# Ternary weight codes by rounding and sign passes, k and v by transposing DMAs, seven weight blocks a slot

**Profiler page.** The page is one execution under the profiler, slowest core; times in us unless marked ns, Lnnn a source line. Parts: engine busy times, 40 slices in busy tenths (PEclk is TensorE's granted clock), DMA queues, the critical chain, the costliest instruction groups (busy, mean ns, idle before and its releaser), DMA issues.

```text
span 2773.3 us, 76893 instructions; the slowest of 8 cores (2755.0 to 2773.3 us)
## 1 busy us (share of the span) xinstructions
PE 2493.7 (90%) x29398; PEld 1438.6 (52%) x29398; DVE 1906.5 (69%) x3163; ACT 1240.2 (45%) x1748; POOL 844.3 (30%) x766
## 2 busy tenths in 40 slices
PE   5888989888898988898647999999999999999998
PEld 3566666666666666565423344444444444444443
DVE  2467678777778778888856866666666666666664
ACT  3666677666667667666322222222222222222221
POOL 3355456555556555555325600000000000000000
PEclk8999999999999999999768999999999999999999
DMA  9443444454444344443535223322232223223222
GB/s 174 125 116 90 125 121 125 129 141 112 128 133 134 107 141 115 136 117 94 179 129 129 46 77 82 75 80 73 73 54 76 76 76 81 77 76 73 54 62 69
DMA packets 283235, 282.96 MB, mean 102 GB/s; under 512 B 211328, under 2 KB 231936, under 8 KB 282368
## 3 DMA queue, kind: packets, MB, share of 16 engines
q1 hardware_dynamic: 278992, 262.25, 34.0%
q0 software_dynamic: 3888, 15.80, 3.5%
HBM read 197.31 MB, written 46.14 MB: 88 GB/s over the span
## 4 chain that ended last, share of the span: by engine, by line
PE 80%; DVE 9%; issue 7%; DMA 1%; ACT 1%; DVEq 1%; POOL 0%; POOLq 0%; ACTq 0%; SPq 0%
PE Fp L1116 15%; PE Fp L1109 15%; PE Fp L1123 12%; PE Gp L798 8%; PE Fp L976 5%; PE Gp L828 5%; PE Gp L941 4%; PE Gp L815 3%; PE Gp L870 2%; PE Fp L984 2%; PE Gp L1123 2%; DVE x1t L1357 1%; PE Fp L1014 1%; PE Fp L1003 1%; DVE Sb L1314 1%
## 5 line engine op out<-in xcount | busy, mean ns | idle before, releaser
L1828 ACT ACTIVATE sil<-Fp,xsc 128x512 f32<-128x512 f32 x256 | 175.5, 686 | 827.9 <-PE Fp L1109 807.0
L1109 PE MATMUL Fp<-wg,xqfm 128*128 128x512 fp8e4 x2048 | 487.7, 381 | 20.2 <-DMA xqfm<-xq 19.2
L1116 PE MATMUL Fp<-wu,xqfm 128*128 128x512 fp8e4 x2048 | 487.4, 381 | 11.8 <-DVE h L1477 11.8
L780 POOL TENSOR_TENSOR lnvo<-lnvo,mhalf 128x1 f32<-128x1 f32 x32 | 18.0, 564 | 1181.4 <-DVE lnvo L1564 1181.4
L1477 DVE SCALAR_TENSOR_TENSOR h<-Fp,xsc,sil 128x512 f32<-128x512 f32 x256 | 191.7, 749 | 235.6 <-PE Fp L1116 223.2
L1109 PEld LDWEIGHTS Fp<-wg,xqfm 128*128 128x128 bf16 x2048 | 201.2, 98 | 265.6 <-issue 26.7
L1116 PEld LDWEIGHTS Fp<-wu,xqfm 128*128 128x128 bf16 x2048 | 200.9, 98 | 256.7 <-issue 17.8
L798 PE MATMUL Gp<-xfm,wqkvT 128*128 128x256 bf16 x2048 | 250.9, 277 | 41.8 <-ACT qkvs L1670 27.0
L798 PEld LDWEIGHTS Gp<-xfm,wqkvT 128*128 128x128 bf16 x2048 | 193.5, 99 | 72.8 <-issue 44.9
L1263 DVE CAST NY<-Fp 128x512 bf16<-128x512 f32 x192 | 132.2, 688 | 100.9 <-PE Fp L984 100.8
L1811 ACT ACTIVATE h<-h,mgc,hsc 128x1024 f32<-128x1024 f32 x128 | 149.8, 1230 | 114.6 <-DVE hsc L1491 114.6
(11 more groups left out here) (194 smaller groups left out, 4527.9 us busy)
## 6 DMA issues: line engine op xcount, KB each, us to landing
wblk<-w SPq DMA_DIRECT2D x192, 512.0 KB, 4.6
x1t<-x SPq DMA_DIRECT2D x32, 512.0 KB, 5.5
x1s<-x1t SPq DMA_DIRECT2D x32, 512.0 KB, 2.9
x1g<-x1s SPq DMA_DIRECT2D x32, 512.0 KB, 3.8
ot<-x1s SPq DMA_DIRECT2D x32, 512.0 KB, 4.0
out<-ot SPq DMA_DIRECT2D x32, 512.0 KB, 2.8
w8s<-w8o SPq DMA_DIRECT2D x96, 128.0 KB, 3.7
xfm<-xT POOLq DMA_DIRECT2D x15, 512.0 KB, 6.8
```

Of the source, the lines that this page charges most:

```text
L1109: r = e.matmul(psg, lhsT=xqfm[:, xb + ic * 128: xb + (ic + 1) * 128], rhs=wg8[:, ic * INNER + cc * 512: ic * INNER + (cc + 1) * 512], star ...
L1116: r = e.matmul(psu, lhsT=xqfm[:, xb + ic * 128: xb + (ic + 1) * 128], rhs=wu8[:, ic * INNER + cc * 512: ic * INNER + (cc + 1) * 512], star ...
L1828: e.activation(out=sil[:, (cc % 2) * 512:(cc % 2) * 512 + 512], in_=psg, func=AF.Silu, scale=xsc[:, 4 + 2 * (t % 2):5 + 2 * (t % 2)]).then ...
```

**Old kernel.**

| what | value |
|---|---|
| median of 3 runs | 2780.65 us (2770.73 to 2853.39) |
| profiled execution | 2774.81 us |
| its span, slowest core | 2773.3 us (cores 2755.0 to 2773.3) |
| PE busy | 2493.7 us (90%) |
| DVE busy | 1906.5 us (69%) |
| ACT busy | 1240.2 us (45%) |
| POOL busy | 844.3 us (30%) |
| granted TensorE clock, by core | 0.960 to 0.971 |

**Reference program.**

```python
mixed = hidden_states @ W_qkv.T
y = causal depthwise conv of mixed, kernel 4
mixed = silu(y); q, k, v = split(mixed)             # 8 key heads, 16 value heads of 64
# per token: Sst *= exp(g); delta = (v - Sst.k) * beta; Sst += k (x) delta; o = Sst.q
x = layernorm(x + (rmsnorm(o * silu(z)) @ W_out.T))

scale = 1.0 / clip(mean(abs(w)), 1e-5)              # one scale for each of w_gate, w_up, w_down
wq = clip(round(w * scale), -1, 1) / scale          # ternary codes
xq = clip(round(x * 127 / max|x|), -128, 127) ...   # activations, by row
x = layernorm(x + bitlinear(silu(bitlinear(x, w_gate)) * bitlinear(x, w_up), w_down))
```

**Change tried.**

- Codes: before, ScalarE computed w*scale + MAGIC, and VectorE subtracted MAGIC and capped at 1 (to bf16), then capped at -1 (to the 8-bit code). Now VectorE computes w*scale + MAGIC in place, one place ahead, and ScalarE takes the sign of the result minus MAGIC straight into the 8-bit code, one place behind.
- k and v: the transposes of TensorE and the copies of ScalarE are gone. For every pair of tiles one DMA transposes k (128x1024) and two transpose v (128x2048), issued in the odd slots on SyncE's queue. GpSimd's two products of k are each split in two, to read the new layout.
- Places: seven a slot instead of six and five; the last block falls in slot 26.
- Two units fewer a slot alternate between the PSUM banks.

```diff
@@ -231,8 +233,8 @@
     NY = sA("NY", [128, 2048], BF16)
     Nt = sA("Nt", [128, 1024], BF16)
     NtL = sA("NtL", [128, 1024], BF16)
-    ktm = sA("ktm", [128, 512], BF16)
-    vtm = sA("vtm", [128, 1024], BF16)
+    ktm = sA("ktm", [128, 1024], BF16)
+    vtm = sA("vtm", [128, 2048], BF16)
     KL = sA("KL", [128, 1024], BF16)
     KB = sA("KB", [128, 1024], BF16)
     Pn = sA("Pn", [128, 1024], BF16)
...
@@ -323,9 +324,7 @@
         return [0, 1] if t == -1 else [t + 2] if 0 <= t < NTT - 2 else []
 
     def place(t, i):
-        if t < 26:
-            return (t + 1) * 6 + i
-        return 162 + (t - 26) * 5 + i if i < 5 else None
+        return (t + 1) * 7 + i
 
     def blocks(t, i, lag, kind):
         k = place(t, i)
...
@@ -334,18 +333,18 @@
         return [(k - lag, WLIST[k - lag][1])]
 
     def tile_of(k):
-        return k // 6 - 1 if k < 162 else (k - 162) // 5 + 26
+        return k // 7 - 1
 
     def tot_at(t):
         return [m for m in range(3) if t == tile_of(WLIST.index(("abs", 32 * m + 31))) + 1]
 
     def unit_order(t):
         seq = [("qkv", t, 0), ("E", t + 1, 0), ("E", t + 1, 1)] + [("tot", m, 0) for m in tot_at(t)] + [
-               ("conv", t, 0), ("kvk", t + 1, 0), ("qkv", t, 1), ("ba", t, 0)] + [("z", tau, 0) for tau in z_tiles(t)] + [
+               ("conv", t, 0), ("qkv", t, 1), ("ba", t, 0)] + [("z", tau, 0) for tau in z_tiles(t)] + [
                ("qkv", t, 2), ("conv", t, 1), ("QK", t + 1, 0), ("QK", t + 1, 1), ("conv", t, 2)] + [
                ("z", tau, 1) for tau in z_tiles(t)] + [
                ("qkv", t, 3), ("OUT", t - 1, 0), ("NT", t + 1, 0), ("OUT", t - 1, 1),
-               ("st", t, 0), ("conv", t, 3), ("kvv", t + 1, 0)]
+               ("st", t, 0), ("conv", t, 3)]
         ok = {"qkv": has_item, "conv": has_item, "ba": has_ba, "st": has_ba, "tot": lambda m: True}
         return [u for u in seq if (ok[u[0]](u[1]) if u[0] in ok else has_tile(u[1]))]
 
...
@@ -407,6 +406,14 @@
 
     def head(buf, p, b, base=0):
         return buf[rows(b), base + p * 64: base + (p + 1) * 64]
+
+    def khead(buf, p, b):
+        h, blk, r = p // 8, (p // 2) % 4, p % 2
+        return buf[rows(b), (blk * 4 + h * 2 + r) * 64:(blk * 4 + h * 2 + r + 1) * 64]
+
+    def vtok(tau, p, b):
+        o = (p // 2) * 256 + (tau % 2) * 128 + (p % 2) * 64
+        return vtm[rows(b), o:o + 64]
 
     def heads(ap, n):
         return ap.rearrange("p (h c) -> p h c", h=n)
...
@@ -457,7 +464,7 @@
             return
         for j in range(0 if k == 0 else k + 3, k + 4):
             sync_load(e, j)
-        for _, n in blocks(t, i, 3, ("tern",)):
+        for _, n in blocks(t, i, 2, ("tern",)):
             m, r = divmod(n, 32)
             e.wait_ge(s_w8, n + 1)
             e.dma_start(out=w8_d[m, :, r * 1024:(r + 1) * 1024], in_=w8o[n % 3][:]).then_inc(s_w8s[n % 3], 16)
...
@@ -477,6 +484,29 @@
         for c in (2 * i, 2 * i + 1):
             e.dma_start(out=(wg8 if m == 0 else wu8)[:, c * 4096:(c + 1) * 4096],
                         in_=w8_d[m, :, c * 4096:(c + 1) * 4096]).then_inc(s_w8l[m], 16)
+
+    def sync_k(e, t):
+        g = (t + 1) // 2
+        if t % 2 == 0 or not 0 <= g < NG:
+            return
+        for k in (0, 1):
+            wait_emptied(e, ("conv", 2 * g - 3, k))
+        e.wait_ge(s_kb, 2 * g)
+        o = (g % 2) * 4096
+        e.dma_start(out=ktm[:].rearrange("p (i c) -> p i c", i=8), in_=qkvs[:, o + 1024:o + 2048],
+                    transpose=True).then_inc(s_ktm, 16)
+
+    def sync_v(e, t):
+        g = (t + 1) // 2
+        if t % 2 == 0 or not 0 <= g < NG:
+            return
+        for u in ((2 * g - 3, 2), (2 * g - 3, 3), (2 * g - 2, 0), (2 * g - 2, 1)):
+            wait_emptied(e, ("conv",) + u)
+        e.wait_ge(s_pw, 4 * g)
+        o = (g % 2) * 4096 + 2048
+        for i in range(2):
+            e.dma_start(out=vtm[:, i * 1024:(i + 1) * 1024].rearrange("p (i c) -> p i c", i=8),
+                        in_=qkvs[:, o + i * 1024:o + (i + 1) * 1024], transpose=True).then_inc(s_vtm, 16)
 
     def sync_slot(e, t):
         if t == -1:
...
@@ -489,24 +519,27 @@
             e.dma_start(out=x1_d[p * 128:(p + 1) * 128, :],
                         in_=x1t[:, (p % 2) * 1024:(p % 2 + 1) * 1024]).then_inc(s_x1s[p % 2], 16)
         sync_w(e, t, 1)
+        sync_w(e, t, 2)
         p = t - 1
         if has_tile(p):
             e.wait_ge(s_hn, p + 1)
             if p >= 1:
                 wait_filled(e, ("OUT", p - 1, 1))
             e.dma_start(out=hnfm[:].rearrange("p (i c) -> p i c", i=8), in_=hn[:], transpose=True).then_inc(s_hnf, 16)
-        sync_w(e, t, 2)
+        sync_k(e, t)
+        sync_w(e, t, 3)
         if has_tile(t):
             if t >= 2:
                 e.wait_ge(s_x1s[t % 2], 16 * (t // 2))
             e.dma_start(out=x1t[:, (t % 2) * 1024:(t % 2 + 1) * 1024],
                         in_=x_d[t * 128:(t + 1) * 128, :]).then_inc(s_xr[t % 2], 16)
         sync_codes(e, t, 1)
-        sync_w(e, t, 3)
+        sync_w(e, t, 4)
         sync_codes(e, t, 2)
-        sync_w(e, t, 4)
+        sync_w(e, t, 5)
         sync_codes(e, t, 3)
-        sync_w(e, t, 5)
+        sync_v(e, t)
+        sync_w(e, t, 6)
 
     def sync_phase1(e):
         sync_setup(e)
...
@@ -678,17 +712,22 @@
             pool_xload(e, t // 2 + 2)
         pool_gate(e, t - 1)
         if has_tile(t):
-            wait_emptied(e, ("kvk", t, 0))
+            e.wait_ge(s_ktm, 16 * (t // 2 + 1))
             e.wait_ge(s_ex, t // 2 + 1)
-            kv = heads(ktm[:], 8).unsqueeze(2).broadcast_to([128, 8, 2, 64])
-            lam = tt16(EX, t, 0, 96).rearrange("p (j r) -> p j r", r=2).unsqueeze(3).broadcast_to([128, 8, 2, 64])
-            wbv = tt16(wb, t, 0, 32).rearrange("p (j r) -> p j r", r=2).unsqueeze(3).broadcast_to([128, 8, 2, 64])
-            e.tensor_tensor(out=KL[:].rearrange("p (j r c) -> p j r c", j=8, r=2), in0=kv, in1=lam,
-                            op=ALU.mult).then_inc(s_kl, 1)
+            kv = ktm[:].rearrange("p (b a h c) -> p a b h c", b=4, a=2, h=2)[:, t % 2]
+            kv = kv.unsqueeze(3).broadcast_to([128, 4, 2, 2, 64])
+            lam = tt16(EX, t, 0, 96).rearrange("p (h b r) -> p b h r", h=2, b=4).unsqueeze(4).broadcast_to([128, 4, 2, 2, 64])
+            wbv = tt16(wb, t, 0, 32).rearrange("p (h b r) -> p b h r", h=2, b=4).unsqueeze(4).broadcast_to([128, 4, 2, 2, 64])
+            for h in range(2):
+                r = e.tensor_tensor(out=KL[:].rearrange("p (b h r c) -> p h b r c", b=4, h=2, r=2)[:, h], in0=kv[:, :, h],
+                                    in1=lam[:, :, h], op=ALU.mult)
+            r.then_inc(s_kl, 1)
             e.wait_ge(s_ku, 2 * t)
             e.wait_ge(s_wb, t // 2 + 1)
-            e.tensor_tensor(out=KB[:].rearrange("p (j r c) -> p j r c", j=8, r=2), in0=kv, in1=wbv,
-                            op=ALU.mult).then_inc(s_kb, 1)
+            for h in range(2):
+                r = e.tensor_tensor(out=KB[:].rearrange("p (b h r c) -> p h b r c", b=4, h=2, r=2)[:, h], in0=kv[:, :, h],
+                                    in1=wbv[:, :, h], op=ALU.mult)
+            r.then_inc(s_kb, 1)
             e.wait_ge(s_sf, 2 * t)
             e.tensor_tensor(out=heads(Sf[:], 8), in0=heads(Sf[:], 8),
                             in1=gam(t, 0).unsqueeze(2).broadcast_to([128, 8, 64]), op=ALU.mult).then_inc(s_sg, 1)
...
@@ -870,29 +909,6 @@
         e.matmul(gbank(u), lhsT=TG[:], rhs=gtri[:, h * 512:(h + 1) * 512], start=True,
                  stop=True).then_inc(filled(u), 1)
 
-    def u_kvk(e, tau):
-        u = ("kvk", tau, 0)
-        if u not in unit_at:
-            return
-        wait_bank_free(e, u)
-        for t, k in ((2 * (tau // 2) - 3, 0), (2 * (tau // 2) - 3, 1)):
-            wait_emptied(e, ("conv", t, k))
-        for m in range(4):
-            r = e.transpose(gbank_bf(u)[:, m * 128:(m + 1) * 128], in_=qkv_ch(tau, 4 + m), identity=identB[:])
-        r.then_inc(filled(u), 1)
-
-    def u_kvv(e, tau):
-        u = ("kvv", tau, 0)
-        if u not in unit_at:
-            return
-        wait_bank_free(e, u)
-        g2 = 2 * (tau // 2)
-        for t, k in ((g2 - 3, 2), (g2 - 3, 3), (g2 - 2, 0), (g2 - 2, 1)):
-            wait_emptied(e, ("conv", t, k))
-        for m in range(8):
-            r = e.transpose(gbank_bf(u)[:, m * 128:(m + 1) * 128], in_=qkv_ch(tau, 8 + m), identity=identB[:])
-        r.then_inc(filled(u), 1)
-
     def u_QK(e, tau, hf):
         u = ("QK", tau, hf)
         if u not in unit_at:
...
@@ -1220,18 +1234,12 @@
             e.tensor_scalar(out=w, in0=w, scalar1=nwcol[:, 0:1], scalar2=None, op0=ALU.mult).then_inc(s_wov, 1)
 
     def v_cap(e, t, i):
-        for k, n in blocks(t, i, 2, ("tern",)):
-            e.wait_ge(s_wmn, n + 1)
-            if n >= 3:
-                e.wait_ge(s_w8s[n % 3], 16 * (n // 3))
-            e.tensor_scalar(out=w8o[n % 3][:], in0=wcap[n % 2][:], scalar1=-1.0, scalar2=None, op0=ALU.max,
-                            saturate=False).then_inc(s_w8, 1)
```

(89 more changed lines are left out.)

**Predicted.** TensorE was taken to bound the first phase's middle, VectorE its last slots. Gains of 30 (transposes), 22 (slots 27 to 31) and 6 us (slots 20 to 26), 58 in all, from about 2775 gave 2717 us, range 2685 to 2755.

**After the run.** The edit cost 0.73% of the run time.

The changed kernel took 2797.53 us (median of 6 executions, 2787.39 to 2892.42) against 2776.65 us for the kernel before on the same chip: a ratio of 1.0073 (95% interval 1.0053 to 1.0094). It is slower by 0.7%, about 20 us, where 2717 us had been forecast with a range of 2685 to 2755.

What follows compares the result with a forecast made beforehand.

Steps and rivals of the forecast that it cites:

- seven places instead of six add a block's work to the early slots, hidden there by the copies that went: First phase, early slots: the added block's work was charged no time, as ScalarE loses its two copies a tile.
- a code block costs one pass like the activations' 907 ns: VectorE's code work: one f32 to f32 pass instead of 775 + 711 ns, about 0.6 us less a block.
- 6 us more in slots 20 to 26, where codes alone are left: Slots 20 to 26, holding only code blocks: a further gain of 6 us.
- the end: Slots 27 to 31, VectorE-bound: all block work goes, 7.4 us a slot, counted as 4.5 us, 22 us in all.
- the transposes: TensorE loses k's and v's transposes, about 1.3 us a tile; taken as 1.1 us over 27 slots, 30 us.
- charged with nothing at 4.7 us each: Transposing DMAs land in 4.7 us each, issued most of a slot ahead on queues about half busy: no cost.
- The other side as it was named: DMAs or SyncE's wait hold up one queue, or sign-pass table loads: 3 us a slot, near 2815 us; slower 0.05.

**Why the prediction was wrong.**

**The main cause.** The change is slower because it works on seven weight blocks a slot, above all because of where the added place was put, and not because of its new passes or its DMAs as such. With the old places (six a slot, then five) and everything else of the change kept, the kernel took 2743.57 us, 0.9897 of the kernel before; with the seven places it took 2797.53 us, 1.0073 of it. By the ratios the seven places cost about 49 us. Some 33 us of that is one pass: VectorE's wide rounding pass of the slot's first place, place 0, which stands behind round 2 of the solve and runs while GpSimd makes its products of k, the state and the decay matrix back to back. There it took up to 5.22 us instead of its median of 0.75 us. Cut to one column in place, with all waits kept, it let the kernel run in 2763.32 us (0.9954), about 33 us less; the pass's ordinary 0.75 us went with it. By stretches, the seven places cost 37.1 us in slots 6 to 19, 23.2 us in slots 20 to 25 and 6.9 us before slot 1, and gave back 8.0 us in slots 1 to 5 and 11.9 us in slots 26 to 31. Why the kernel loses time before slot 1 was not traced.

**Step that failed first: "seven places instead of six add a block's work to the early slots, hidden there by the copies that went".** This counted the extra place as ScalarE's and VectorE's busy time and asked only whether they had room. It did not ask what stands behind the place in VectorE's order and who works beside it. Behind it stands the update of NY for round 3, with no slack: TensorE idled 3.56 us for it, and the granted clock was 0.53 for the 6 us after that. The even slots from 6 to 19 took 45.1 us instead of 39.7 us, the odd ones 41.1 instead of 42.2 us: 29.1 us more over the fourteen slots. With six and five places all else equal, even and odd slots took 40.8 and 40.6 us.

**Step mis-sized: "a code block costs one pass like the activations' 907 ns".** The mean was 1378 ns (132.3 us for 96). The median was 0.75 us, and 71 of the 96 passes were under the estimate; 14 took 1.46 to 2.12 us and 11 took 4.7 to 5.2 us. With the old places the mean was 897 ns, and the estimate would have held. The kernel before held the warning, in the longest of its passes from f32 to bf16 (min/median/max in ns):

```profile
L1233 DVE TENSOR_SCALAR wcap<-wblk x96: 675/685/2611, 373.1 to 1436.9; 128x1024 bf16<-128x1024 f32 x96
```

Each of its code passes over 1.1 us began while GpSimd was in a product and ended about 0.55 us behind that product's end.

**Step with the wrong sign: "6 us more in slots 20 to 26, where codes alone are left".** Slots 20 to 25 took 267.7 us instead of 252.4 us. This is a second effect of seven places, and it did not go with the long pass (266.8 us with that pass cut to one column), but it went with the old places (244.5 us). In the trace of the changed kernel ScalarE's sign pass waits there for the stores of earlier codes, 13.2 us over three waits of up to 6.0 us (22.1 us over six with the pass cut to one column, none with the old places), because the stores stand on one queue behind the store of x1 and there are only three buffers. That this queue is the cause of the 15 us is read from the waits and not shown: with the rounding pass moved behind the normalization of hn these waits fell to 6.7 us, and the stretch still took 270.3 us. More buffers, or the stores ahead of x1, were not tried.

**Right in sign, somewhat large: the end.** Slots 27 to 31 without weight blocks were to give 22 us. Slots 26 to 31 took 231.5 us instead of 249.8 us, 18.3 us less, 17 us of it in the last five. About 5 us of the 17 came with the old places too.

**Right in sign, too large in size here: the transposes.** 30 us were forecast from taking k's and v's transposes off TensorE. (The forecast took 1.3 us a tile for them; v's 34.3 us and half as much for k make 1.6 us over 32 tiles, and k's own row, 12.9 us with no idle time, 1.5.) Putting them back into the changed kernel cost about 10 us (2803.97 and 2807.66 us against 2797.53), and 14 us where the rounding pass stood behind the normalization of hn; the intervals of these runs overlap, so the size is not known better than that. The transposing DMAs, charged with nothing at 4.7 us each, landed in 6.6 us for k and 6.1 us for v (medians). In slots 6 to 19, beside the seven places, they cost more than they saved: with TensorE's transposes put back these took 594.4 us instead of 602.9 us on the same cores, and with the pass moved 594.5 instead of 600.7 us. What in the DMAs or in GpSimd's divided products of k costs this was not traced. With the old places these slots took 567.7 us, with the DMAs in.

**The other side as it was named** had the DMAs hold up the one queue, or the sign pass cost table loads, for 2815 us. Neither was the main cause: the table loads stayed 98 in number, and giving up the DMAs made the kernel slower in all. The queue did hold something up, the code stores, through the number of places.

**How the long pass comes about.** It is a wait and not slower work. On all eight cores every rounding pass of over 1 us ended 0.54 to 0.56 us behind the end of an instruction of GpSimd. In the 11 slots where it took over 4 us on the core looked at, that was the last of the products Eb, although the pass had started during a product KB; and GpSimd's small copy behind Eb took 0.65 us there instead of 0.19. A three-operand form of the pass was stretched alike, a median of 3.9 us for 14 of them, with that copy at 1.18 us in 11 slots; a one-column pass at the same point took 0.20 us. So one engine at a time went through its wide SBUF work. The Trainium skill, "SBUF — State Buffer", section "SBUF: two separate sides", says that VectorE and GpSimd share one pair of ports by an exclusive lock, taken by a VectorE instruction in a two-port mode or with two SBUF inputs, and that "the other fully blocks". That both wide forms were held up agrees with it; which port mode the first form ran in is not seen in a trace. The same section of the Trainium skill says that the lock is held for one instruction. In the even slots VectorE sat through the products of KB, Sf and both of Eb, four or five instructions, before it got its turn. In slots 21, 23 and 25 it got it after a single product, and the product behind was the longer one (in slots 23 and 25 Sf, 1.49 instead of 1.03 us). What decides how many products VectorE waits for is open.

**Why moving the pass alone did not show this.** With the pass moved behind the normalization of hn its maximum was 2.1 us, yet the kernel took 2794.44 us. ScalarE's sign pass two places on needs that block, waited 4.58 us for it in the slot looked at (54.6 us in the kernel), and held back the emptying of z's bank; TensorE idled 2.99 us for that. A fix that shortens an instruction but hands its result over later is no test of the instruction. Cutting the work in place, with order and waits kept, was.

**What to carry to other kernels.**

Before a wide SBUF pass is given a new place, look at what GpSimd does at that time in the slot, and count the rest of GpSimd's unbroken run before the pass, as 11 of 14 passes had to wait for it here; then ask which update stands right behind it in the same engine's order. Work that "fits" by busy time costs nothing only at places with slack. One more block a slot needs one more such place, and by the waits seen here also a free buffer and a store that is not queued behind something late. Spread by parity, an odd number of blocks a slot loads every second slot, so look at slots one by one and not at a mean.

**What the runs showed of the hardware.**

- A 128x1024 f32 rounding pass of VectorE took 0.65 to 0.78 us alone and 3.1 to 5.2 us when it started inside an unbroken run of GpSimd products (KL, KB, Sf, Eb) of about 6 us. The products kept their lengths (Sf 1.03 us), and the pass ended 0.55 us behind the last.
- The pass delayed what GpSimd did next: a 128x6 copy took 0.65 us behind it instead of 0.19, and a product that followed a short wait of VectorE took 1.49 us instead of 1.03.
- Beside other products of GpSimd the pass took 1.46 or 2.12 us, again to 0.55 us behind the end of the one product it had met.
- TensorE idle for 3.56 us was followed by 6 us at a granted clock of 0.53, in which eight matmuls of z took 3.57 us against 1.90 us in the next slot. For these eight alone that is 1.67 us on top of the idle time.
- A sign activation from f32 to the 8-bit code took 1142 ns for 128x1024, the scaled copy to f32 that it replaced 1234 ns; table loads stayed 98.
